# Audio tower on one core: six blocks of integers turned by DMA, and the seam between attention and feed-forward rearranged

### What does this kernel compute?

```python
h = _L0_tok_ref(x, ...)                      # embedding, gated MLP, layer norm -> (16, 250, 256)
h = h + _L0_attn_ref(_layernorm(h), ...)     # 16 heads, causal softmax, latent keys and values
h = h + _L0_ffn_ref(_layernorm(h), ...)

def _quant_per_tensor(x):
    scale = jnp.maximum(jnp.max(jnp.abs(x)), 1e-6) / 127.0
    return (jnp.round(x / scale), scale)     # one scale for the whole tensor
def _qlinear(x2d, w, b):
    xq, sx = _quant_per_tensor(x2d); wq, sw = _quant_per_tensor(w)
    return (jnp.matmul(xq, wq.T) + b[None, :]) * (sw * sx)
# feed-forward of (4000, 256): 256 -> 1024 -> 256
h = _qlinear(x.reshape(-1, D), w1, b1)
h = jax.nn.gelu(h, approximate=False)
o = _qlinear(h, w2, b2)
```

### Which lines change?

Six things are done. Blocks 2 to 7 of the integers are turned by transposing DMAs from SBUF to SBUF, issued by SyncE, in place of TensorE and VectorE; these read all 128 partitions, so partitions 96 to 127 of the second half of each block's integers are cleared, once, in the fill of the first part, by two memsets on GpSimd. Of the first two blocks, which TensorE still turns, ScalarE makes the integers of the second while VectorE makes those of the first. The first layer's scale and bias columns are made after the integers. The last eight heads of the last batch go round five banks and not two. The last batch's residual is on VectorE and not on GpSimd. The last batch's maximum is taken per tile.

```diff
-        n2_absmax = keep("n2_absmax", [P, BATCHES])
+        n2_absmax = keep("n2_absmax", [P, BATCHES + 1])
+        def head_bank(b, h):
+            if b.n == BATCHES - 1 and h >= MAX_HEADS:
+                return (ps_s[:, 0, :], ps_s[:, 1, :], ps_s[:, 2, :], ps_t[:, 0, :], ps_t[:, 1, :])[(h - MAX_HEADS) % 5]
+            return ps_t[:, h % 2, :]
+        def head_before(b, h):
+            if b.n == BATCHES - 1 and h >= MAX_HEADS:
+                return h - 5 if h >= MAX_HEADS + 3 else -1
+            return h - 2
...
+            def clear_rows(half_of, parts_done):            # GpSimd, first part
...
+                tiles = n2_rows[96:P, half_of * half:(half_of + 1) * half, :]\
+                    .rearrange("p (i s t) d -> p i s (t d)", s=2, t=2)
+                pool.wait_ge(s_part3[0], parts_done)
+                pool.memset(tiles[:, 1 - half_of:4 - half_of, 1, :], 0.0).then_inc(s_clear, 1)
+                pool.wait_ge(s_clear, half_of + 1)
...
                 third_part(b[3], 0)
+                clear_rows(0, 4)
...
                 third_part(b[4], 0)
+                clear_rows(1, 5)
...
                 inverse_root(b[14], 2)
-                residual(b[15])
                 inverse_root(b[15], 2)
...
                 attention_rows(b[15], 0)                     # VectorE
+                residual(b[15])
                 norm2_range(b[12])
                 residual_moments(b[15])
...
             def norm2_range(b):
-                wait(dve, s_n2, 2 * b.n + 2)
-                dve.tensor_reduce(n2_absmax[0:TT, b.n:b.n + 1], n2_rows[0:TT, 2 * b.n:2 * b.n + TILES, :], AX.XY,
-                                  ALU.max, apply_absolute_value=True).then_inc(s_absmax, 1)
+                tiles = 1 if b.n == BATCHES - 1 else TILES
+                for t in range(0, TILES, tiles):
+                    wait(dve, s_n2, 2 * b.n + t + tiles)
+                    dve.tensor_reduce(n2_absmax[0:TT, b.n + t:b.n + t + 1],
+                                      n2_rows[0:TT, 2 * b.n + t:2 * b.n + t + tiles, :], AX.XY,
+                                      ALU.max, apply_absolute_value=True).then_inc(s_absmax, 1)
...
         def _(sp):                                           # feed-forward
+            for m in range(FIRST, BLOCKS):
+                sp.wait_ge(f_ints, m - FIRST + 1)
+                if m >= 4:
+                    sp.wait_ge(f_h_mm, (m // 2 - 1) * FC)
+                sp.dma_start_transpose(x_t[m // 2 % 2][:, m % 2, :, :], integers_at(m, 1, P))\
+                    .then_inc(f_xd[m % 4], 16)
...
-                pool.wait_ge(f_first, 2 * FIRST - 1) if m == FIRST else pool.wait_ge(f_ints, m - FIRST)
+                pool.wait_ge(f_first_act, 1) if m == FIRST else pool.wait_ge(f_ints, m - FIRST)
...
+            act.wait_ge(f_scale, 2)
+            act.activation(integers_at(1, 0), rows_of(1), ACT.Copy, scale=n2_inv[0:TT, 0:1]).then_inc(f_first_act, 1)
             act.wait_ge(f_scale, 4)
...
-                    if s + 1 < SUPERS and h in (0, 2):
-                        turned(2 * (s + 1) + h // 2)         # VectorE
...
-                    if s + 1 < SUPERS and h in (0, 2):
-                        transposed(2 * (s + 1) + h // 2)     # TensorE
...
                 for b in range(2):
-                    pe.wait_ge(f_xq, 2 * s + b + 1)
+                    if s == 0:
+                        pe.wait_ge(f_xq, b + 1)
+                    else:
+                        pe.wait_ge(f_xd[(2 * s + b) % 4], 16 * ((2 * s + b - FIRST) // 4 + 1))
```

More of the change, by code:

```diff
@@ L246, in attention @@
         s_pad = sem("s_pad")
+        s_clear = sem("s_clear")
         s_table = sem("s_table")
@@ L461, in residual @@
                 pool.tensor_tensor(rows, y_attn[:, :, :], rows, ALU.add).then_inc(s_h2, 1)
+            def clear_rows(half_of, parts_done):
+                if half_of == 0:
+                    pool.wait_ge(s_pre_ev, 8)
+                    pool.wait_ge(s_wq, 3)
+                else:
+                    pool.wait_ge(s_ints, 2)
+                tiles = n2_rows[96:P, half_of * half:(half_of + 1) * half, :]\
[3 more added lines that the diff above has]
+                pool.wait_ge(s_clear, half_of + 1)
             def third_part(b, side):
@@ L576, in exponentials @@
                     wait(act, s_shift_mm, b.n * HEADS + h + 1)
-                    act.activation(probs[g % 2][:, :, j, :], ps_t[0:TT, h % 2, 0:3 * TT], ACT.Exp,
+                    act.activation(probs[g % 2][:, :, j, :], head_bank(b, h)[0:TT, 0:3 * TT], ACT.Exp,
                                    scale=HEAD_DIM ** -0.5).then_inc(s_exp, 1)
@@ L619, in norm2 @@
                 if b.n == BATCHES // 2:
-                    act.wait_ge(s_ints, 2)
+                    act.wait_ge(s_clear, 2)
+                if b.n == 3:
+                    act.wait_ge(s_clear, 1)
                 wait(act, s_shift[2], b.n + 1)
@@ L1082, in attention_rows, with residual @@
                                   y[:, :, 0:HEAD_DIM], scale, ALU.mult).then_inc(s_attn[t], 1)
+            def residual(b):
+                for t in range(TILES):
+                    wait(dve, s_attn[t], b.n + 1)
+                wait(dve, s_h2, b.n)
+                rows = h2[:, 2 * b.n:2 * b.n + TILES, :]
+                dve.tensor_tensor(rows, y_attn[:, :, :], rows, ALU.add).then_inc(s_h2, 1)
             def residual_moments(b):
@@ L1465, in shifted @@
                     else:
-                        wait(pe, s_exp, b.n * HEADS + h - 1)
-                    pe.matmul(ps_t[0:TT, h % 2, TT:3 * TT], k[:, 0:TT], q[:, 0:SEQ], start=not masked_there,
+                        wait(pe, s_exp, b.n * HEADS + head_before(b, h) + 1)
+                    pe.matmul(head_bank(b, h)[0:TT, TT:3 * TT], k[:, 0:TT], q[:, 0:SEQ], start=not masked_there,
                               stop=False, skip_group_check=True)
-                    mm = pe.matmul(ps_t[0:TT, h % 2, 0:TT], k[:, TT:SEQ], q[:, TT:SEQ], start=False,
+                    mm = pe.matmul(head_bank(b, h)[0:TT, 0:TT], k[:, TT:SEQ], q[:, TT:SEQ], start=False,
                                    stop=masked_there, skip_group_check=True)
                     if not masked_there:
-                        mm = pe.matmul(ps_t[0:TT, h % 2, 0:SEQ], ident_bf[0:TT, 0:TT], diagonal[:, 0:2, :],
+                        mm = pe.matmul(head_bank(b, h)[0:TT, 0:SEQ], ident_bf[0:TT, 0:TT], diagonal[:, 0:2, :],
                                        start=False, stop=True, skip_group_check=True)
@@ L1933, in feed_forward, with rows_of, integers_at @@
         words = region // 2
[L1934 to L1940, removed]
+        tails = [gelu[:, FC - 1 - m, BATCHES * SEQ - region:BATCHES * SEQ] for m in range(FIRST)]
+        def rows_of(m, count=TT):
+            return flat[0:count, m * region:(m + 1) * region]
+        def integers_at(m, bf, count=TT):
+            where = tails[m][0:count, :] if m < FIRST else rows_of(m - 1, count)
             return where[:, bf * words:(bf + 1) * words].bitcast(BF16 if bf else I16)
-        x_t = [sb(f"x_t{i}", [P, 2, KC * BLOCK_TILES, TT + 1], BF16) for i in range(2)]
+        x_t = [sb(f"x_t{i}", [P, 2, BLOCK_TILES * KC, P], BF16) for i in range(2)]
         words_t = [t[:, :, :, :].rearrange("p b c n -> p (b c n)").bitcast(F32) for t in x_t]
@@ L1971, in feed_forward @@
         f_scale = sem("f_scale")
+        f_first_dve = sem("f_first_dve")
+        f_first_act = sem("f_first_act")
         f_first = sem("f_first")
@@ L1976, in feed_forward @@
         f_xq = sem("f_xq")
+        f_xd = [sem(f"f_xd{i}") for i in range(4)]
         f_h_mm = sem("f_h_mm")
@@ L2044, in _ @@
                 if s == SUPERS - 1:
-                    act.wait_ge(f_nt, 1)
+                    act.wait_ge(f_nt, FIRST)
                 for h in range(FC):
@@ L2068, in _ @@
         def _(dve):
-            dve.memset(g_absmax[:, :], 0.0).then_inc(f_zero, 1)
             dve.tensor_reduce(n2_range[:, :], n2_absmax[:, :], AX.X, ALU.max).then_inc(f_range, 1)
@@ L2081, in _ @@
             dve.reciprocal(n2_inv[:, :], n2_scale[:, :]).then_inc(f_scale, 1)
-            dve.tensor_tensor(scale1[:, :], n2_scale[:, :], w_range[:, 0:1], ALU.mult).then_inc(f_scale, 1)
-            dve.wait_ge(f_scale, 3)
-            dve.tensor_scalar(bias1[:, :], f_b1_col[:, :], scale1[:, 0:1], None, ALU.mult).then_inc(f_scale, 1)
             def first_integers():
                 dve.wait_ge(f_scale, 2)
[L2088 to L2091, removed]
+                dve.tensor_scalar(integers_at(0, 0), rows_of(0), n2_inv[0:TT, 0:1], None, ALU.mult)\
+                    .then_inc(f_first_dve, 1)
+                for m, ints in ((0, f_first_dve), (1, f_first_act)):
+                    dve.wait_ge(ints, 1)
                     dve.tensor_copy(integers_at(m, 1), integers_at(m, 0)).then_inc(f_first, 1)
@@ L2095, in turned @@
                 dve.wait_ge(f_nt, m + 1)
-                if m >= 4:
-                    dve.wait_ge(f_h_mm, (m // 2 - 1) * FC)
```

(19 more changed lines are left out.)

### What does the profiler show before the change?

How to read it: one execution, slowest core, us unless ns; L and a number is a source line. 1 busy time by engine, 2 the same in 40 slices (tenths; PEclk the granted TensorE clock), 3 DMA queues, 4 the chain that set the end, 5 groups by cost and what they waited for, 6 DMA issues and landing times. The chain is left out here.

```text
span 502.0 us, 11966 instructions
## 1 busy us (share of the span) xinstructions
PE 454.3 (90%) x3782; PEld 362.5 (72%) x3782; DVE 440.1 (88%) x1784; ACT 366.2 (73%) x750; POOL 114.8 (23%) x163
## 2 busy tenths in 40 slices
PE   5988799999999999999999999999898838883997
PEld 5766588888878787888878787888676624331996
DVE  3768999999999999999999999999998656999675
ACT  1244677698888888898878889887866645995980
POOL 4012212222223222223313122222221127300000
PEclk9999999999999999999999999999999967997899
DMA  8809557093744738191845547273672000000244
GB/s 234 295 4 123 89 71 95 21 109 48 81 75 55 90 40 110 19 126 37 93 58 72 79 51 97 31 115 50 92 102 27 2 1 1 1 0 1 81 124 124
DMA packets 38899, 36.68 MB, mean 73 GB/s; under 512 B 4243, under 2 KB 38326, under 8 KB 38838
## 3 DMA queue, kind: packets, MB, share of 16 engines
q1 hardware_dynamic: 37862, 34.87, 46.1%
q10 hardware_dynamic: 976, 1.05, 0.7%
HBM read 6.65 MB, written 4.10 MB: 21 GB/s over the span
## 5 line engine op out<-in xcount | busy, mean ns | idle before, releaser
L577 ACT ACTIVATE probs<-ps_t 125x375 f32<-125x375 f32 x256 | 116.3, 484 | 30.2 <-PE ps_t L1473 19.4
L1044 DVE CUSTOM_DVE_ANT_0 masked<-ps_s,causal 125x250 bf16<-125x250 f32 x256 | 91.3, 414 | 0.0
L449 POOL TENSOR_TENSOR rstd<-var_eps,minus_half 125x2 f32<-125x2 f32 x48 | 34.6, 720 | 196.7 <-DVE var_eps L1024 71.2
L1468 PE MATMUL ps_t<-q_stack,k_stack 112*125 112x250 bf16 x256 | 70.2, 280 | 2.5 <-ACT probs L577 1.3
L1380 PE MATMUL bank_a<-w_sb,hid_t 128*125 128x256 f32 x256 | 61.0, 382 | 1.4 <-ACT hid_t L559 1.4
L1040 DVE CUSTOM_DVE_ANT_0 masked<-ps_s,causal 125x125 bf16<-125x125 f32 x256 | 58.4, 285 | 4.4 <-PE ps_s L1443 2.8
L1470 PE MATMUL ps_t<-q_stack,k_stack 112*125 112x125 bf16 x256 | 55.2, 218 | 0.0
L465 POOL TENSOR_TENSOR parts<-rest,parts 128x500 bf16<-128x500 f32 x32 | 35.3, 1104 | 83.0 <-ACT parts L608 83.0
L1486 PE MATMUL ps_y<-probs,values 125*32 125x250 f32 (+1 forms) x1024 | 53.2, 327 | 0.8 <-ACT probs L577 0.5
L1380 PEld LDWEIGHTS bank_a<-w_sb,hid_t 128*125 128x125 f32 x256 | 45.8, 188 | 8.4 <-ACT hid_t L559 2.6
L1442 PE MATMUL ps_s<-k_stack,q_stack 96*125 96x125 bf16 x256 | 47.3, 225 | 4.7 <-DVE score_max L1044 2.2
(11 more groups left out here) (170 smaller groups left out, 1027.1 us busy)
## 6 DMA issues: line engine op xcount, KB each, us to landing
q_stack<-parts SPq DMA_DIRECT2D x96, 128.0 KB, 4.2
k_stack<-parts SPq DMA_DIRECT2D x96, 128.0 KB, 5.3
out<-h SPq DMA_DIRECT2D x16, 224.0 KB
n_rows<-f_w_t SPq DMA_DIRECT2D x2, 1024.0 KB, 9.4
x_sb<-x SPq DMA_DIRECT2D x2, 750.0 KB, 10.4
n_rows<-w_t ACTq DMA_DIRECT2D x1, 512.0 KB, 3.4
w_sb<-w_t SPq DMA_DIRECT2D x1, 512.0 KB
out<-h SPq DMA_DIRECT2D x16, 26.0 KB
```

The lines of the kernel that those rows point to most:

```text
L577: act.activation(probs[g % 2][:, :, j, :], ps_t[0:TT, h % 2, 0:3 * TT], ACT.Exp, scale=HEAD_DIM ** -0.5).then_inc(s_exp, 1)
L1044: dve.tensor_tensor_reduce(masked[:, j, TT:], ps_s[0:TT, 1 + j // 2, j % 2 * SEQ:(j % 2 + 1) * SEQ], causal[:, :], 1.0, LOWEST, ALU.add, A ...
L1468: pe.matmul(ps_t[0:TT, h % 2, TT:3 * TT], k[:, 0:TT], q[:, 0:SEQ], start=not masked_there, stop=False, skip_group_check=True)
```

### How long did it take before?

| What | Value |
|---|---|
| median of three runs | 503.92 us (503.65 to 503.99) |
| profiled execution | 503.9 us, span 502.0 us |
| PE busy | 454.3 us (90%) |
| DVE busy | 440.1 us (88%) |
| ACT busy | 366.2 us (73%) |
| POOL busy | 114.8 us (23%) |
| mean granted TensorE clock | 0.976 of full speed |

### What happened to the run time?

Faster: a run takes 1.1% less time than it did.

| | before | after |
|---|---|---|
| median beside each other, 4 runs each | 503.96 us | 498.11 us |
| ratio (95% interval) | | 0.9892 (0.9861 to 0.9923) |
| second comparison, 11 and 6 runs | 503.16 us | 499.57 us |
| ratio (95% interval) | | 0.9927 (0.9903 to 0.9950) |
| profiled execution, its span | 503.9, 502.0 us | 497.69, 495.9 us |

The kernel is faster, by 5.85 us in the first comparison and 3.6 us in the second; over all runs of both kernels the medians are 503.56 and 498.94 us, 4.6 us apart. Single executions of the same kernel differ by up to 3 to 3.5 us (before: 501.41 to 504.89 us in 34 runs; after: 497.69 to 500.67 us in 10), so one pair of traces must be read stage by stage before its difference is believed.

What follows compares the result with a forecast made beforehand. VectorE, with its maxima and six turned copies, was taken to set the first layer's end, ScalarE leading after the change. Savings of 4.4 + 0.35 + 0.8 - 0.2 = 5.35 us gave 498.6 us, range 497.4 to 502.0 us.

Steps and rivals of the forecast that it cites:

- First layer: First feed-forward layer: without VectorE's six turned copies ScalarE's gelus lead, the maxima end at 456.3 us, saving 4.4 us.
- Slow transfers as the way to the other side: First layer: turning transfers at 8 us each, one after another, move the maxima's end to about 476 us, kernel 519 us.
- Handover: Ahead of the first layer: ScalarE's integers spare VectorE 0.75 us, TensorE's two turns then bind, about 0.35 us left.
- Last batch: End of last batch: bank wait gone 0.3 us, residual on VectorE 0.2 us, maximum per tile 0.3 us; 0.8 us summed.
- Cleared rows: Fill of the first part: some 3 us of clearing on GpSimd costs at most 0.2 us.

### Why the kernel is faster, and where the prediction was right and wrong

The main cause is that the six copies of turned blocks have left VectorE in the first layer of the feed-forward. From the first gelu to the last maximum the kernel took 40.61 us before and 37.10 us after. With the turning by DMA alone put into the old kernel this stretch was 37.67 us and the kernel 3.8 us faster (499.79 beside 503.56 us); with the turning alone taken out of the new one it was 40.54 us, and almost all of the gain was gone (503.13 us). In eight traces the stretch is 36.9 to 37.7 us without the copies and 40.5 to 41.2 us with them.

The forecast was 498.6 us, 5.35 us less; the two comparisons gave 5.85 and 3.6 us less. Its terms:

- *First layer, 4.4 us.* The mechanism was right: VectorE was the limit through its copies, ScalarE takes the lead without them, and no gelu waits for a turned block. The size was off: 3.5 us. The term that was mis-sized is the end: the forecast let one half maximum of 1.1 us follow the last gelu. It is two, 2.3 us. VectorE works on the pair before until the last gelu ends (both at 451.9 us), so both halves are still to come. Taking the first pair of maxima one gelu at a time, tried to start VectorE earlier, gave nothing (37.41 us): VectorE only waited 0.34 and 0.95 us for ScalarE.
- *Slow transfers as the way to the other side, 8 us for a turned block.* They landed in 3.2 us.
- *Handover, from the load of the gelu table to the first gelu, 0.35 us.* Measured 0.33 us (7.66 to 7.33 us).
- *Last batch, 0.8 us.* Measured 0.95 us (11.62 to 10.67 us from batch 14's residual to the load of the gelu table), in every trace that has these parts, the one with the turning undone too. How the five banks, the residual on VectorE and the maximum per tile share it was forecast, but not tested.
- *Cleared rows, at most 0.2 us lost.* Mis-sized: from batch 0's residual to batch 1's 1.01 us was lost (19.31 to 20.32 us), of which 0.4 us came back in the next batch in three of the four traces that have the memset there, so 0.6 us in all. In the fourth trace, a second one of the new kernel, the next batch lost another 0.35 us, and why stays open. The forecast gave 0.2 us without a reason. What counted was that GpSimd's memset of 1.37 us blocked VectorE: two operations on two columns took 1.25 and 1.18 us in place of 0.17 and 0.16 us, and TensorE was then idle for 0.8 of three microseconds in which it had no idle time with the memset elsewhere. With the memset moved behind the next small GpSimd operations they took 0.17 and 0.16 us again and the 1.01 us was gone.
- *Not in the forecast: the execution.* Of the 6.1 us between the first two profiled spans, 2.27 us were there before the change did anything. The trace's clock records show TensorE at full speed from 17.5 us on before and from 8.2 us on after; the same 16 small matmuls took 3.41 and 1.84 us. A second trace of the same new kernel had full speed from 16.7 us and 3.41 us again, and lost 1.73 us of the lead, so the change does not cause that part. The second layer took 0.36 us longer, with the clock back 8.01 us after the last maximum against 7.28 us; in eight traces that layer's length follows the clock's return. Whether the change itself makes it come back later is not settled: it came after 7.4 to 9.1 us in the five traces with turning by DMA, and after 6.9 to 7.9 us in the three without.

The change's own stages sum to -0.6 + 0.95 + 0.33 + 3.5 = 4.2 us, without the 0.36 us of the second layer; between two traces with TensorE's clock up at the first gelu the first layer gave 3.7 us (40.61 and 36.88 us), and the sum would be 4.4 us. That lies in the intervals of both comparisons (3.9 to 7.0 us and 2.5 to 4.9 us, from the ratios), and near the 4.6 us between the medians of all runs. So the forecast promised 1.15 us too much (0.9 us in the first layer and 0.4 us in the cleared rows, less 0.15 us in the last batch), and that the first comparison came within 0.5 us of it was luck: that comparison lies above what the stages give. What makes one run longer than another was not settled. An early clock alone does not make a run short: in the traces with the turning undone and with the first pair split the clock was up at 8.5 and 8.3 us, fell to half speed from about 15 to 18.6 us after TensorE had waited 1.97 and 2.55 us for weights, and batch 0's residual came at 93.29 and 93.78 us, as late as with a late clock. And 34 small matmuls from 1.1 us on, put into the old kernel, did not lower its median (504.07 us beside 503.56 us).

### What carries over to other kernels?

When two engines pass work along in pairs and each needs the same time for a pair (2.17 us here), cutting only the last pair in two does not let its first half start early: the consumer is still at the pair before, and both halves follow the producer's end. A finer cut of the pairs before it was not tried. Before a side engine is given new work that nobody waits for, look at what the engines on the path do in the same microseconds: a long memset on GpSimd belongs beside VectorE work that does not stop for it. And compare two traces by the lengths of stages between common instructions, not by their ends, with TensorE's clock in each stage beside them.

### What did the runs show of the hardware?

- VectorE was held by a GpSimd memset for as long as that lasted, inside an operation's own duration and with no releaser shown (1.25 us for 0.17 us). The second memset of the same size, at 122.37 us, ran beside maxima, a copy and products that read an input from PSUM, and their durations were those of the kernel before (0.42, 0.30 and 0.87 us); with the first memset moved, the stretch around the second took 24.26 us, and before, without any, 24.24 us. The Trainium skill, in "SBUF — State Buffer", Who interferes with whom, says that GpSimd and VectorE share a pair of ports, held by one for a whole instruction, and names tensor_scalar among the operations that can take it. The traces agree: the operations held were tensor_scalar ones from SBUF.
- A DMA that turns a block of 128 partitions by 1024 two-byte elements from SBUF to SBUF landed 3.1 to 3.3 us after its issue in the trace of the kernel after, next to 1.25 us of its queue's time (median); the longest of all traces was 4.0 us, with the first memset moved.
- When TensorE's clock comes up differs between launches of one program: full speed was recorded from 8.2 us on in one execution of the kernel after and from 16.7 us on in the other, and 16 small matmuls took 1.84 or 3.41 us. Ahead of its first record the windows view prints 1.00, so there only the matmuls' durations show the lower speed.
- The clock can fall again early. In two of eight traces it was at half speed (1.2 GHz) from about 15 to 18.6 us, after waits of 1.97 and 2.55 us for weights, and the early start was lost (batch 0's residual at 93.3 and 93.8 us against 91.4 to 91.9 us); in another trace it held through a wait of 2.84 us. Later, in one execution of a nearly identical kernel, it fell at 357.5 us, after TensorE had been busy for 1.64 us of 3 us, and that cost about 1.35 us.
- After the pause ahead of the second layer, each microsecond by which the clock came back later made the layer about 0.5 us longer (6.86 us and 37.57 us, 9.13 us and 38.68 us, six traces in order between).
